# Top-1 routing moved into the preceding attention, expert regions of full size, and a new ScalarE order in the last attention

## The edit

Phase 4 gets the feed-forward's front. VectorE normalises each finished group a second time, PE makes its logits, VectorE picks the expert, and two matmuls with running counts give each token's rank in its expert. GpSimd scatters the group at once. The loops are written out to 11 to 13 steps. Each expert has a region of 4096 rows, so that slots need no totals; a table made at the end gives each tile its expert and its row. The wide buffer (34816 rows, 17.8 MB) is filled with zeros at the start of the kernel. Phase 5 keeps only the softmax's denominator and the tiles; SyncE reads each tile's row from the table. In phase 6, ScalarE's exp moves behind the query and key copies and Square, PE turns probabilities after the scores, and they use two PSUM banks.

```diff
+TOKENS = NB * P
+WIDE = NE * TOKENS + 2048
+        wide_x = nc.dram_tensor("wide_x", (WIDE, D), F32, kind="Internal").ap()
 def phase_start(eng, k):
             if k > 0:
                 eng.wait_ge(phase_done, ENGINES * k)
+                eng.sem_inc(passed, 1)
 def attn2_pe(pe):
+                if within(n, 3, NG + 3):
+                    pe.wait_ge(s.xn2, n - 2)
+                    at_least(pe, s.rl_read, n - 3)
+                    for i in range(G):
+                        ins = pe.transpose(bank[7][:, i * P:(i + 1) * P], tokens2[:, (n - 3) * G + i, :], ident[:, :])
+                    ins.then_inc(s.r_ps, 1)
...
+                if within(n, 3, NG + 3):
+                    pe.wait_ge(s.r_sb, n - 2)
+                    for i in range(G):
+                        ins = pe.matmul(bank[7][:, i * NE:(i + 1) * NE], turned[:, i * P:(i + 1) * P], wr[:, 2, :],
+                                        start=True, stop=True)
+                    ins.then_inc(s.rl_ps, 1)
...
+                if within(n, 4, NG + 4):
+                    pe.wait_ge(s.chosen, n - 3)
+                    pe.matmul(bank[2][:, 0:G * NE], upper[:, :], hits, start=True, stop=False)
+                    pe.matmul(bank[2][:, 0:G * NE], ones[:, :], counted, start=False, stop=True)\
+                      .then_inc(s.rank_ps, 1)
 def attn2_pool(pool):
+                if within(n, 2, NG + 2):
+                    pool.wait_ge(s.mv2, (n - 1) * G)
+                    pool.tensor_tensor(rs_2[:, 0, u, :], mv_2[:, u, :, 1], epss[:, 0:G], ALU.add).then_inc(s.ve2, 1)
+                    pool.wait_ge(s.ve2, n - 1)
+                    pool.tensor_tensor(rs_2[:, 1, u, :], rs_2[:, 0, u, :], mhalf[:, 0:G], ALU.pow)\
+                        .then_inc(s.rstd2, 1)
+                if within(n, 5, NG + 5):
+                    pool.wait_ge(s.slotted, n - 4)
+                    for i in range(G):
+                        b = (n - 5) * G + i
+                        pool.indirect_dma_start(wide_x, bass.IndirectOffsetOnAxis(ap=slot_out[:, b:b + 1], axis=0),
+                                                tokens2[:, b, :], None).then_inc(loads.scattered, 16)
 def attn2_dve(dve):
+            def choose(m):
+                at = slice(m * G, (m + 1) * G)
+                dve.wait_ge(s.rl_ps, m + 1)
+                link(dve.tensor_tensor(lg[:, at, :], bank[7][:, 0:G * NE]..., rb..., ALU.add))
+                dve.sem_inc(s.rl_read, 1)
+                link(dve.reduce_max(gtmp[:, at], lg[:, at, :], AX.X))
+                link(dve.tensor_tensor(gc[:, at, :], lg[:, at, :], per_tile(gtmp[:, at]), ALU.subtract))
+                link(dve.tensor_scalar(marks[:, :, :], gc[:, at, :], 0.0, None, ALU.is_equal))
+                link(dve.tensor_tensor(marks[:, :, :], marks[:, :, :], order..., ALU.mult))
+                link(dve.reduce_max(gtop[:, 1, at], marks[:, :, :], AX.X))
+                link(dve.tensor_tensor(hits..., marks[:, :, :], per_tile(gtop[:, 1, at]), ALU.is_equal))
+                link(dve.tensor_tensor_scan(seen_to[:, :], seen_on[:, :], seen[:, :], 0.0, ALU.mult, ALU.add))
+                dve.tensor_copy(seen_e[:, :, 0], seen_to_e[:, :, 4]).then_inc(s.chosen, 1)
+            def place(m):
+                dve.wait_ge(s.chosen, m + 1)
+                dve.wait_ge(s.rank_ps, m + 1)
+                ...
+                link(dve.tensor_tensor(marks..., ranks, hits, ALU.mult))
+                dve.sem_inc(s.rank_read, 1)
+                link(dve.reduce_sum(gtop[:, 1, m * G:(m + 1) * G], marks[:, :, :], AX.X))
+                dve.tensor_copy(slot_out[:, m * G:(m + 1) * G], gtop[:, 1, m * G:(m + 1) * G]).then_inc(s.slotted, 1)
             def step(n, u):
+                if within(n, 4, NG + 4):
+                    choose(n - 4)
                 if within(n, 0, NG - 1):
                     ln_stats(dve, s, n + 1, 1 - u, G)
+                if within(n, 2, NG + 2):
+                    for i in range(G):
+                        dve.bn_stats(bn_2[:, u, i, :], tile((n - 2) * G + i)).then_inc(s.bn2, 1)
+                    hold(dve, s.bn2, (n - 1) * G)
+                    for i in range(G):
+                        dve.bn_aggr(mv_2[:, u, i, :], bn_2[:, u, i, :]).then_inc(s.mv2, 1)
...
+                if within(n, 2, NG + 2):
+                    dve.wait_ge(s.rstd2, n - 1)
+                    for i in range(G):
+                        b = (n - 2) * G + i
+                        ins = dve.tensor_scalar(tokens2[:, b, :], tile(b), mv_2[:, u, i, 0:1],
+                                                rs_2[:, 1, u, i:i + 1], ALU.subtract, ALU.mult)
+                    ins.then_inc(s.xn2, 1)
...
+                if within(n, 4, NG + 4):
+                    place(n - 4)
-            steps(dve, step, NG + 1, 2, 3)
+            for n in range(NG + 4):
+                step(n, n % 2)
+            table(dve, s, NG, P, NT)          # 14 dependent operations, 6 of them 312 wide
 def sorted2_sp(sp, f):
+            def row(m):
+                return sp.value_load(row_of[0:1, ds(m, 1)], min_val=0, max_val=WIDE - P)
-                sp.dma_start(xin[:, u, 0:D], slots_x[ds(m * P, P), :]).then_inc(parity_in(s, u), 16)
+                sp.dma_start(xin[:, u, 0:D], wide_x[ds(row(m), P), :]).then_inc(parity_in(s, u), 16)
...
-                    sp.dma_start(slots_y[ds((m - 2) * P, P), :], yout[:, u, 0:D]).then_inc(parity_out(s, u), 16)
+                    sp.dma_start(wide_x[ds(row(m - 2), P), :], yout[:, u, 0:D]).then_inc(parity_out(s, u), 16)
 def sorted2_dve(dve, f):
-            sorted_front_dve(dve, f)
+            phase_start(dve, f.phase)
+            dve.wait_ge(s.ex, 1)
+            dve.reduce_sum(gtmp[:, :], ga2, AX.X).then_inc(s.lg, 1)
+            dve.wait_ge(s.lg, 1)
+            dve.reciprocal(gtop[:, 0, :], gtmp[:, :]).then_inc(s.lg, 1)
 def attn3_pe(pe):
             def turn_probs(m, u, i):
-                at_least(pe, s.pt_sb, 2 * m + i)
+                at_least(pe, s.pt_sb, 2 * m - 1 + i)
...                                       # bank[6] becomes (bank[6], bank[3])[i]
-                if within(n, 2, N3 + 2):
-                    pe.wait_ge(s.probs, n - 1)
-                    turn_probs(n - 2, u, 0)
                 if within(n, 1, N3 + 1):
                     pe.wait_ge(s.kt_sb, n)
...                                       # scores, .then_inc(s.s_ps, 1)
                 if within(n, 2, N3 + 2):
+                    pe.wait_ge(s.probs, n - 1)
+                    turn_probs(n - 2, u, 0)
                     turn_probs(n - 2, u, 1)
 def attn3_act(act):                       # exp of group n-2, before first in the step
-                if within(n, 2, N3 + 2):
-                    act.wait_ge(s.shift, n - 1)
-                    ...
-                    ins.then_inc(s.ex, 1)
                 if within(n, 1, N3 + 1):
                     act.wait_ge(s.qkt_ps, n)
...                                       # copies of q and k, then Square
                     ins.then_inc(s.sq, 1)
+                if within(n, 2, N3 + 2):
+                    act.wait_ge(s.shift, n - 1)
+                    ...
+                    ins.then_inc(s.ex, 1)
 def _(sp):
+            for i in range(WIDE // (16 * P)):
+                sp.dma_start(wide_x[i * 16 * P:(i + 1) * 16 * P, :].rearrange("(p r) d -> p (r d)", p=P),
+                             w1[:, :, :].rearrange("p a b -> p (a b)")).then_inc(const.slots, 16)
```

More of the change, by code:

```diff
@@ L147, in __init__ @@
         self.bn2, self.mv2, self.ve2, self.rstd2, self.xn2 = self.l_ps, self.lg, self.gt_ps, self.gt_sb, self.bb_ps
+        self.r_ps, self.r_sb, self.rl_ps, self.rl_read = self.gb, self.bb, self.up_ps, self.w1
+        self.chosen, self.rank_ps, self.rank_read, self.slotted = self.act, self.cnt_ps, self.h, self.w0
         self.vt_ps, self.vt_sb = self.qkv_ps, self.sq
@@ L175, in __init__ @@
         self.kv3 = sem("kv3")
+        self.wide = sem("wide")
         self.scattered = sem("scattered")
@@ L257, in build @@
         mask8 = sb("mask8", [P, NB * S2], U8)
+        seen = sb("seen", [P, NE * 5])
+        seen_to = sb("seen_to", [P, NE * 5])
+        seen_on = sb("seen_on", [P, NE * 5])
+        start_of = sb("start_of", [P, NE])
+        marks = sb("marks", [P, G, NE])
+        bn_2 = sb("bn_2", [P, 2, G, 6])
+        mv_2 = sb("mv_2", [P, 2, G, 2])
+        rs_2 = sb("rs_2", [P, 2, 2, G])
         psum = ctx.enter_context(nc.psum_tensor("banks", [P, 8, BANK], F32))
@@ L709, in build @@
         v2, pT2 = work[0:S2, 512:1024], work[0:S2, 1024:1536]
+        seen_e = seen[:, :].rearrange("p (e n) -> p e n", n=5)
+        seen_to_e = seen_to[:, :].rearrange("p (e n) -> p e n", n=5)
+        hits, counted = seen_e[:, :, 1:5], seen_to_e[:, :, 0:4]
+        tokens2 = xall[:, :].rearrange("p (b d) -> p b d", d=D)
+        turned = xnT[:, 1, :]
+        ROUTE = 9
         def attn2_pe(pe):
@@ L714, in attn2_pe @@
             pe.wait_ge(loads.l2, 16 * 5)
+            pe.wait_ge(loads.ffn2, 16 * 2)
             def step(n, u):
```

(123 more changed lines are left out.)

6 lines of the change are left out of this document (4 added, 2 removed).

## The program it belongs to

```python
x = x + L2_xattn(layernorm(x), ctx)           # one head, 77 keys, width 128
# L2 ffn: each token goes to one of 8 experts
logits = xn @ router_w + router_b             # xn = layernorm(x)
route = softmax(logits, axis=1)
max_prob, max_ind = max(route), argmax(route)
for e in range(8):
    a, g = split(xn @ w1[e], 2)               # 128 -> 2 x 512
    y = silu(a) * g @ w2[e]                   # 512 -> 128
    out = where(max_ind == e, y, out)
x = x + out * max_prob
# L3 attention: 2 heads; keys are 77 context rows (masked) and the sequence's own 128 rows
q, k, v = ln @ Wq.T, concat(xn_ctx @ Wk.T, ln @ Wlk.T), concat(...)
attn = softmax(mask(rmsnorm(q) * SCALE @ rmsnorm(k).T))
x = x + (attn @ v) @ Wo.T + bo
```

## Where the time went without the edit

| what | value |
|---|---|
| time, median of 3 | 1609.77 us (1608.8 to 1611.91) |
| the profiled execution's own time | 1611.05 us |
| its span | 1609.1 us |
| mean granted PE clock | 0.864 |
| busy: PE, DVE, ACT, POOL | 81%, 54%, 44%, 25% |

### Profiler output for the unedited kernel

One profiled execution on the slowest core, in us unless ns is written; L12 is line 12 of the kernel. 1 busy time (PEld: TensorE's weight loads), 2 busy tenths in 40 slices (PEclk: granted clock), 3 DMA queues, 4 the chain that ended last, 5 costly groups with the idle time before them and its releaser, 6 DMA issues.

```text
span 1609.1 us, 26695 instructions
## 1 busy us (share of the span) xinstructions
PE 1296.7 (81%) x7807; PEld 1033.0 (64%) x7808; DVE 868.6 (54%) x2396; ACT 700.6 (44%) x1677; POOL 408.4 (25%) x577
## 2 busy tenths in 40 slices
PE   7999952629997999999996899887319994787488
PEld 6999851416776999999986566555206662565346
DVE  4888765310103777777776376657402323776543
ACT  4666621214443666666662234343103332666331
POOL 1111025770003333333312000022250004665200
PEclk9999956558998999999996599977559996999679
DMA  8200010122321000000004000000021110000001
GB/s 204 86 0 0 0 40 26 40 102 83 108 85 30 14 12 11 13 13 11 11 4 164 0 9 7 3 1 24 11 90 53 41 41 23 16 15 7 1 14 39
DMA packets 56611, 58.56 MB, mean 36 GB/s; under 512 B 12673, under 2 KB 46513, under 8 KB 55409
## 3 DMA queue, kind: packets, MB, share of 16 engines
q1 hardware_dynamic: 50411, 45.26, 9.3%
q0 software_dynamic: 6144, 12.60, 2.7%
HBM read 35.98 MB, written 21.86 MB: 36 GB/s over the span
## 4 chain that ended last, share of the span: by engine, by line
PE 65%; DVE 12%; POOL 8%; issue 6%; ACT 4%; DMA 2%; DVEq 1%; POOLq 1%; SPq 0%; ACTq 0%
PE banks L375 13%; PE banks L483 7%; PE banks L498 6%; POOL slots_x L1674 5%; PE banks L1495 5%; PE banks L1956 4%; PE banks L1838 4%; PE banks L1848 4%; PE banks L1503 4%; PE banks L524 3%; PE banks L510 3%; PE banks L1974 2%; PE banks L1352 2%; ACT sb_raw L1141 1%; DVE sb_X L2087 1%
## 5 line engine op out<-in xcount | busy, mean ns | idle before, releaser
L375 PE MATMUL banks<-sb_ctxT,sb_fold 96*128 (+1 forms) x1536 | 250.3, 299 | 9.6 <-POOLq L285 9.0
L375 PEld LDWEIGHTS banks<-sb_ctxT,sb_fold 96*128 96x128 f32 x1536 | 217.0, 194 | 10.7 <-POOLq L285 9.2
L483 PE MATMUL banks<-sb_work 128*128 128x128 f32 x960 | 136.0, 278 | 2.0 <-issue 1.8
L317 POOL TENSOR_TENSOR sb_ve<-sb_mv,sb_epss 128x1 f32<-128x1 f32 (+1 forms) x104 | 20.6, 198 | 453.3 <-DVE sb_mv L312 453.3
L579 ACT COPY sb_work<-banks 128x256 f32<-128x256 f32 (+1 forms) x160 | 78.2, 489 | 106.2 <-PE banks L510 103.5
L483 PEld LDWEIGHTS banks<-sb_work 128*128 128x128 f32 x960 | 119.9, 191 | 4.8 <-issue 2.1
L1503 PEld LDWEIGHTS banks<-sb_w,sb_hid 128*128 128x128 f32 x704 | 88.7, 192 | 40.3 <-issue 26.3
L1674 POOL DMA_INDIRECT slots_x<-sb_xall,sb_raw x96 | 93.2, 970 | 82.5 <-DVE sb_raw L1753 29.4
L1495 PE MATMUL banks<-sb_xall,sb_w 128*128 (+1 forms) x224 | 111.5, 617 | 2.1 <-DVE sb_X L2060 1.2
L2087 DVE SCALAR_TENSOR_TENSOR sb_X<-banks,sb_gates,sb_X 128x128 f32 (+1 forms) x256 | 82.4, 349 | 43.7 <-PE banks L1503 29.2
L674 DVE TENSOR_REDUCE sb_top<-banks 128x6 f32<-128x462 f32 (+1 forms) x160 | 85.7, 535 | 35.1 <-PE banks L498 35.0
(11 more groups left out here) (247 smaller groups left out, 2701.6 us busy)
## 6 DMA issues: line engine op xcount, KB each, us to landing
slots_x<-sb_w SPq DMA_DIRECT2D x4, 1024.0 KB, 13.5
sb_w<-in_L_w SPq DMA_DIRECT2D x16, 256.0 KB, 3.1
sb_score<-slots_x SPq DMA_DIRECT2D x16, 256.0 KB, 2.7
slots_y<-sb_silu SPq DMA_DIRECT2D x16, 256.0 KB, 2.3
sb_raw<-in_L_w SPq DMA_DIRECT2D x1, 4096.0 KB, 14.2
sb_score<-slots_x SPq DMA_DIRECT2D x39, 64.0 KB, 1.8
slots_y<-sb_silu SPq DMA_DIRECT2D x39, 64.0 KB, 1.5
sb_fold<-in_L_w SPq DMA_DIRECT2D x1, 2048.0 KB, 19.0
```

Of the source, the lines that this page charges most:

```text
L375: ins = pe.matmul(dst[:, 2 * i * S2:2 * (i + 1) * S2], fold_w[:, (h + i) * P:(h + i + 1) * P], ctxT[:, ds(first_seq * S2, 2 * S2)], start= ...
L483: ins = pe.matmul(bank[7][:, 0:D], probsT[:, i * P:(i + 1) * P], vals[:, i * P:(i + 1) * P], start=(i == 0), stop=(i == a.wide // P - 1))
```

## Timing with the edit

New time over old: 1.0048, so close to no change.

The changed kernel takes 1619.06 us, median of 12 runs (1614.99 to 1623.63), against 1610.89 us for the kernel before in the same number of runs: ratio 1.0048, 95% interval 1.0038 to 1.0058. It is slower by 8 us; 1583 us had been forecast.

A forecast was written before the change was run, and what follows sets the result against it. The prediction took VectorE to bound the merged attention's groups and PE the tile loop. From 1610 us it took off 37 us for the merge and added 10 us for the last attention: 1583 us, between 1564 and 1603 us.

The forecast's parts named there:

- 37 us saved by the merge: Between layer 3's attention before the feed-forward and the steady expert tiles: 88 - 42 - 4 - 5 = 37 us saved.
- I read the group at 11.1 us with all ten stages in flight, VectorE-bound.: Attention before the feed-forward: VectorE's 5.47 us per group plus about 5.3 us of added routing work; group 11.1 us.
- The attention grows from 71 us to about 113 us: Attention before the feed-forward: longer groups, four emptying steps (about 22 us) and the table (5 us) bring about 113 us.
- 4 to 5 us more for the last scatters and the phase change: Between that attention and the first tile: 4 to 5 us added for the last scatters and the phase change.
- The tile loop is PE-bound and keeps its time, the table reads included.: Expert tile loop: bound by PE, so SyncE's reads of the tile table add no time.
- The last attention loses 9 us, perhaps 15.: Last attention: exp ends about 1 us later behind Square, costing 0.5 to 0.6 us in each of 16 steps.
- GpSimd hides, and the wide buffer's zero fill costs nothing.: GpSimd's about 8.5 us per group hides in the merged attention; the 18 MB zero fill runs free under the first attention.
- The way to slower.: Merged attention's new PE waits add 2.5 us in twelve steps (30 us), last attention loses 15 us: 1618 us; slower 0.07.

## Afterwards

### Why the prediction was wrong

The forecast was 1583 us (1564 to 1603), faster with a chance of 0.90; the kernel took 1619.06 us against 1610.89 us, slower by 0.5%. The sum was 37 us saved by the merge less 10 us lost in the last attention. The main cause is new waits in two loops that had been costed by the work of one engine: in the attention before the feed-forward PE waits for PSUM banks that VectorE gives back late (18.5 us), and in the tile loop each load's issue is held up by reads of the tile table (9.1 us). So the merge gained 12.9 us in place of 37, and the 12.8 us lost in the tile loop and the 11.3 us in the last attention outweighed it. With the larger of the bank waits out, no table reads (so tiles at rows that aren't the routed ones) and the last attention put back, the kernel took 1584.75 us. The fastest kernel run that keeps the routed rows took 1600.54 us; the three gains with these rows, 18.5, 4.3 and 11.3 us, would give some 1585 us if they add, which is an estimate.

**"I read the group at 11.1 us with all ten stages in flight, VectorE-bound."** This step, the length of a group of four sequences with the routing merged in, failed first. VectorE's work was sized near: 9.9 us busy per group against the forecast's 5.47 and 5.3, together 10.8 us, its small operations 0.17 to 0.24 us against 0.18. But the group took 13.8 us, with VectorE idle 3.0 us before each row maximum. PE waits 5.3 us at the head of its step for the PSUM bank that holds the router's logits, until VectorE, which comes to them late in its own order, has read them; then keys, queries and scores follow in PE's order, and VectorE waits for those. The 7.6 us of PE and ScalarE and the 6.2 us of VectorE come one after the other. With PE's router work moved behind the scores the kernel took 1606.3 us; with the ranks (each token's place among those of its expert) also moved out of the keys' bank it took 1600.5 us, 18.5 us less than the changed kernel, and the group 10.8 to 11.0 us. The forecast was right for a kernel without these handovers. The sum did not ask, for each bank that PE takes back, how late in VectorE's order the read stands.

The Trainium skill, in "PSUM — Partial Sum Buffer", section "PSUM bank collisions raise a hardware error", has the bank (in one quadrant of the partitions) and not the address as what two engines must not touch together. No run here shows such a collision, nor that the bank alone binds: the logits and the ranks also lay at addresses that the turned tokens and the keys write. What the traces show is the price in a schedule: two small results that shared banks 7 and 2 with other work tied PE to VectorE's pace.

**"The attention grows from 71 us to about 113 us", and 4 to 5 us more for the last scatters and the phase change.** From VectorE's first operation of the attention to the end of the table of tiles it took 132.5 us in the changed kernel and 112.9 us with both handovers gone, the figure forecast. The last scatters and the phase change took 6.4 us in both, from the table's end to the first load of the next phase: GpSimd issued its last 16 scatters without a break, in the changed kernel the last one 2.7 us after the table had ended. So this term was some 2 us too small.

**"The tile loop is PE-bound and keeps its time, the table reads included."** Wrong. The loop went from 132.2 to 145.0 us. With rows from the loop's counter instead of the table it took 134.4 us, and the kernel 9.1 us less. PE was busy 99% of that stage before, and I took this for slack elsewhere. It was slack in the mean: the load of the tile after next stood in one queue behind a store that waits for VectorE, and had little time left. Each read adds 0.65 to 0.85 us ahead of an issue. In the changed kernel's trace a load was issued at 1227.00 us and had landed at 1228.82 us; PE's sequencer went on at 1228.85 us, and finished the expert number's read for the next matmul at about 1231.65 us, after the matmuls queued before it had ended at 1231.38 us. That is the idle time that the profile calls issue. It is so throughout: from 1236 to 1310 us PE's sequencer went on 0.04 us after the landing in 19 of 20 tiles and stood there 0.52 us per tile, against 0.13 us with rows from the counter, where the loads had landed 0.07 to 0.56 us before it went on, and 0.14 us in the kernel before. The step from there to the idle matmuls is read from times and wasn't isolated. Moving the reads ahead of their waits gave 4.3 us of the 9.1 us, since the load's read still follows the store.

The Trainium skill's "DMA: Bandwidth & Descriptors", section "Latency and other measured facts", puts the floor of a `tensor_load` at about 600 ns. The trace has the read instruction itself under that, at 0.27 us, and the whole delay ahead of an issue, with the register work and the assertion behind the read, above it, at 0.65 to 0.85 us.

**The last attention loses 9 us, perhaps 15.** Held. The step grew from 8.95 to 9.67 us (0.5 to 0.6 us had been forecast), and with that part alone put back the kernel took 1607.8 us, 11.3 us less. The mechanism was the one forecast: exp goes behind the projection and Square, and VectorE's product and sum follow it.

**GpSimd hides, and the wide buffer's zero fill costs nothing.** Held in the full groups, where GpSimd worked 2.8 to 7.5 us of 13.8; at the attention's end it was late, as said above. For the 17.8 MB fill: from 32 to 90 us of the span PE was busy throughout in both kernels, while the DMA engines moved 395 GB/s with the fill and 96 GB/s without. The seven traces with the fill reached the row maximum of the attention 0.2 to 4.9 us after the one without it (1052.4 us). That difference arose in the first 34 us, and with it goes the first entry of PE's full clock (2.4 GHz) in the trace: at 19.2 us without the fill, at 19.5 and 19.9 us in the two that were 0.2 and 0.5 us later, at 31.0 us in the changed kernel's. Whether the fill has a part in that isn't shown.

**The way to slower.** It was named as new waits on PE at the lower clock, 2.5 us more in each of twelve steps (30 us), and 15 us lost in the last attention, 1618 us in all, and given 0.07. A full group was 2.7 to 3 us longer, but the handovers cost 18.5 us and not 30; the tile loop was not in it. That 1618 us is so near to 1619 us is luck. The granted clock was 0.75 in those groups, and 0.84 and 0.69 in the 10.8 us and 11.0 us groups, so the clock is not what made them long.

Of the merge's gain, 12.9 us came out at first. With both handovers gone it was 32.5 us (148.2 to 115.7), near the 37 us of the sum: the sizes were sound, the overlap was not.

### What to carry to other kernels

When work is moved into a loop that has room, sum each engine, and then walk each shared buffer's ring: from the engine that gives it back, through everything queued behind the engine that takes it, and back to the first. The loop costs at least that sum. Put the instruction that takes the buffer back as late in its engine's order as its result allows, and small results in the bank whose reader is done earliest. A register read ahead of a DMA issue is in the path of whatever waits for that DMA: ask where it stands relative to the waits in its queue, even where the bottleneck engine looks 99% busy.

### What was unexpected of the hardware

A read of one table entry by SyncE put 0.65 to 0.85 us ahead of each DMA issue, though its instruction takes 0.27 us. A loop whose PE was busy 121.5 of 122 us grew by 12.8 us, of which 10.6 us went away with the reads.

Removing a wait can leave its like behind it: after the logits' bank was freed, PE's wait per group went from 5.3 to 1.9 us and only moved to the next bank; the second edit was needed to reach the group of 10.8 to 11.0 us, of which VectorE is busy 9.8 us.
